# Mixture of experts, LoRA and two masked mixtures on one core: two buffers of gate and up weights for three

## The chip, the cores and the metric

The kernel runs on one core of a Trainium2 chip. The metric is the device time of one execution in microseconds, as the median of several runs. TensorE multiplies matrices, VectorE (DVE), ScalarE (ACT) and GpSimd (POOL) do elementwise work, and SyncE (SP) issues nearly all DMAs.

## The reference

Four residual layers on x (2 batches of 1024 tokens, 256 features, float32); c is `cond_8` (2 x 8):

```python
# layer 0: two of eight experts for each batch, by softmax(c), and a shared expert
mlp(x, g, u, d) = (gelu_tanh(x @ g) * (x @ u)) @ d           # g, u: 256 x 1024, d: 1024 x 256
x = x + sum_e w[b, e] * mlp(x, gate[e], up[e], down[e]) + mlp(x, shared_gate, shared_up, shared_down)
# layer 1: LoRA adapters, mixed by c
x = x + x @ W_base.T + b_base + 2.0 * sum_e c[b, e] * (x @ A[e].T) @ B[e].T
# layers 2 and 3: eight masked matrices, mixed by c
x = x + x @ (sum_g c[b, g] * weight[g] * mask).T + bias      # twice, each with its own weights
```

## The kernel before

**Tiling.** The inner dimension of an expert is cut into 8 chunks of 128. Each batch has three experts (shared, first, second), so there are 24 chunks for a batch and 48 in all, numbered c. For each chunk there are four blocks of 128 x 128 of up weights (U0, U1) and gate weights (G0, G1), and 128 x 256 of down weights. The tokens of a batch are two halves of 512.

**Numbers in two parts.** Each float32 operand is split into a rounded part (`high`, a cast by ScalarE) and the rest (`low`, a subtraction by VectorE), and each product is three matmuls (`three_passes`: high by high, low by high, high by low).

**Fewer products.** Chunks 0 and 1 (`PLAIN` = 2) are multiplied in the plain way. From chunk 2 on, GpSimd forms four sums of the weight blocks (`gate_up_sums`, lines 334 to 337: E1 and E3, then E2, then E4), and seven block products with sums of x replace eight. With four down products, each iteration c of the main loop on TensorE has 11 products, 33 matmuls, in this order: two first products (G0, E1), a down product of chunk c-2, two more (E2, G1), a down product of chunk c-1 (half 1 of the tokens, the first that needs `h_low` of that chunk and half), E3, two more down products, E4, U1. In some iterations from 28 on, products of the later layers are added (`later_layers`).

**Weights of a chunk.** `load_gate_up` on SP fills `gu_raw[:, c % WS]`, GpSimd writes the sums beside it, `gate_up_high` on ScalarE casts the seven blocks to `gu_high` (line 374), `gate_up_low` on VectorE subtracts (line 575) to `gu_low`, and TensorE waits for both (`gate_up_ready`). With WS = 3 the sums of chunk c are made three iterations ahead, when `h_low` of chunk c-4 is done, and the cast and the subtraction two iterations ahead. ScalarE's order in an iteration is `seed_y`, `hidden_high` twice, `take_t0`, `take_p5`, `gelu_step` 0, `down_high`, `gate_up_high`, then other work and `gelu_step` 1. VectorE's is `hidden_step` twice for chunk c-1, `down_low`, `hidden_low` twice (line 604), `recombine` (lines 610, 612), `gate_up_low`, and then the work of the later layers.

**The later layers' weights.** Sixteen matrices `g` (two layers of eight groups) are loaded by `load_g` into two buffers and added up on VectorE by `mix_term(n)` for group q = n // 2 and batch n % 2 (lines 636, 639). `mix_term(n)` stands in iteration `MIX_AT[n]`, behind `gate_up_low`:

```python
MIX_AT = (*range(5, 16), 16, 16, 17, 17, 18, 18, 19, 19, 20, 20, 23, 23, 30, 30, 31, 31, 32, 32, 33, 33, 34)
```

**SP's list.** Its DMAs are issued in the written order, and a wait holds back all that is behind it. `load_gate_up(c)` waits until the buffer's last chunk, c - WS, is cast and split; `load_down(c)` until chunk c-2's down weights are. After one turn (c = 3) the first two `g`, the second batch's x and eight small parameter loads follow. `load_g(q)` also waits until its buffer has been used.

Of the kernel before, what the change touches and what calls it, by code (L numbers as in the profile page):

```python
# [30 lines left out]
SHARED = EXPERTS  # L31
JOBS = 1 + TOP_K
CHUNKS = JOBS * CPE
ALL = BATCHES * CHUNKS
# [3 lines left out]
PLAIN = 2  # L38
# [2 lines left out]
U0, U1, G0, G1, E1, E3, E2, E4 = range(8)  # L41

R1, R2, R3, R4, R5, R6, R7, X01 = range(8)
WS = 3
DS = 2
GS = 2

# [30 lines left out]
def bass_moe_lora_masked_mixtures(nc, xT, cond, w_gate_up, w_down, w_base, lora_a, lora_b,  # L78
                                  mix, masks, bias1, biases, outT):
    with ExitStack() as ctx:  # L80
# [113 lines left out]
        up0_done = sem("up0_done")  # L194
# [52 lines left out]
        @block.sync  # L247
        def _(sp):
            def load_gate_up(c, expert):
                s = c % WS  # L250
                if c >= WS:
                    sp.wait_ge(guh_done, c - WS + 1)
                    sp.wait_ge(gul_done, c - WS + 1)
                sp.dma_start(gu_raw[:, s, 0:4, :].rearrange("p k n -> p (k n)"), w_gate_up[expert, c % CPE]
                             ).then_inc(gu_in[s], 16)

            def load_down(c, expert):
                s = c % DS
                if c >= DS:
                    sp.wait_ge(dnh_done, c - DS + 1)  # L260
                    sp.wait_ge(dnl_done, c - DS + 1)
                sp.dma_start(dn_raw[:, s, :], w_down[expert, c % CPE]).then_inc(dn_in[s], 16)

            def load_x0(k, t):
                sp.dma_start(xblock(0, k, t), xT[0, t, :, k, :]).then_inc(x0_in[k][t], 16)

            def load_g(q):
                if q >= GS:
                    sp.wait_ge(mix_done, BATCHES * (q - GS + 1))
                sp.dma_start(g[:, q % GS, :], mix[:, q, :]).then_inc(g_in[q % GS], 16)  # L270

            load_gate_up(0, SHARED)
            load_x0(1, 0)
            load_x0(1, 1)
            for k in range(KT):
                sp.wait_ge(x0_in[k][1], 16)
            load_gate_up(1, SHARED)
            load_down(0, SHARED)
            load_gate_up(2, SHARED)

            expert = [SHARED]
            for c in range(WS, ALL):
                if c % CPE == 0:
                    b, j = c // CHUNKS, c % CHUNKS // CPE
                    if c == CPE:
                        sp.wait_ge(pick_done, 1)
                    if j == 0:
                        expert.append(SHARED)
                    else:
                        expert.append(sp.value_load(pick_safe[0:1, b, j - 1:j], min_val=0, max_val=EXPERTS - 1))  # L290
                load_gate_up(c, expert[c // CPE])
                load_down(c - 2, expert[(c - 2) // CPE])
                if c == WS:
                    for q in range(GS):
                        load_g(q)
                    for t in range(HALVES):
                        sp.dma_start(x[:, 1, :, half(t)], xT[1, t]).then_inc(x1_in[t], 16)
                    for dst, src in ((la, lora_a), (lb, lora_b), (base, w_base), (m, masks), (bias, biases),
                                     (b1_row, bias1.unsqueeze(0).to_broadcast([P, HID]))):
                        sp.dma_start(dst[:], src).then_inc(small_in, 16)  # L300
                    for b in range(BATCHES):
                        sp.dma_start(lora_w[:, b:b + 1], cond[b].unsqueeze(1).to_broadcast([EXPERTS, RANK])
                                     ).then_inc(small_in, 16)
                for q in range(GS, TERMS):
                    if c == MIX_AT[BATCHES * (q - GS) + 1] + 4:
                        load_g(q)
            for c in range(ALL - 2, ALL):
                load_down(c, expert[c // CPE])
            for n in range(KT * HALVES):
                sp.wait_ge(final_out, n + 1)  # L310
                sp.dma_start(outT[0, n % KT, :, half(1 - n // KT)], y[:, n, :]
                             ).then_inc(stored, 16)
            for n in range(KT * HALVES):
                sp.wait_ge(final_out, KT * HALVES + n + 1)
                sp.dma_start(outT[1, n % KT, :, half(1 - n // KT)], last_y[n]).then_inc(final_stored, 16)
            sp.wait_ge(stored, 16 * KT * HALVES)
            sp.wait_ge(final_stored, 16 * KT * HALVES)

        @block.gpsimd
        def _(pool):  # L320
            steps = 0

            def step(ins):
                nonlocal steps
                steps += 1
                ins.then_inc(pool_step, 1)
                pool.wait_ge(pool_step, steps)

            def gate_up_sums(c):
                s = c % WS  # L330
                pool.wait_ge(gu_in[s], 16 * (c // WS + 1))
                if c >= PLAIN + 2:
                    pool.wait_ge(hl_done[1], c - PLAIN - 1)
                step(pool.tensor_tensor(gu_raw[:, s, E1:E3 + 1, :], gu_raw[:, s, U1:G0 + 1, :],  # L334
                                        gu_raw[:, s, U0:U0 + 1, :].to_broadcast([P, 2, P]), ALU.subtract))
                step(pool.tensor_tensor(gu_raw[:, s, E2, :], gu_raw[:, s, E1, :], gu_raw[:, s, G0, :], ALU.add))
                pool.tensor_tensor(gu_raw[:, s, E4, :], gu_raw[:, s, G1, :], gu_raw[:, s, E2, :], ALU.subtract  # L337
                                   ).then_inc(gusum_done, 1)

            step(pool.memset(eye[:], 0.0))  # L340
            step(pool.affine_select(out=eye[:], in_=eye[:], compare_op=ALU.not_equal, fill=1.0, base=0,
                                    pattern=[[-1, P]], channel_multiplier=1))
            for c in range(PLAIN, ALL):
                gate_up_sums(c)
                if c == PLAIN + 4:
                    pool.wait_ge(small_in, 16 * SMALL)
                    step(pool.tensor_scalar(lora_w2[:], lora_w[:], LORA_SCALING, 0.0, ALU.mult, ALU.add))
                    for b in range(BATCHES):
                        pool.tensor_scalar(la_w[:, b, :], la[:], lora_w2[:, b:b + 1], 0.0, ALU.mult, ALU.add
                                           ).then_inc(la_done, 1)  # L350
                    pool.tensor_tensor(diagonal(base[:].rearrange("p k n -> p (k n)")), diagonal(
                        base[:].rearrange("p k n -> p (k n)")), eye[:].unsqueeze(1).to_broadcast([P, KT, P]), ALU.add
                                       ).then_inc(base_done, 1)

        @block.scalar
        def _(act):
# [11 lines left out]
            def gate_up_high(c):  # L368
                s = c % WS
                if c >= PLAIN:  # L370
                    act.wait_ge(gusum_done, fast(c))
                    if c >= WS:
                        act.wait_ge(up0_done, c - WS + 1)
                    act.copy(gu_high[:, s, 1:8, :], gu_raw[:, s, 1:8, :]).then_inc(guh_done, 1)  # L374
                else:
                    act.wait_ge(gu_in[s], 16)
                    act.copy(gu_high[:, s, 0:4, :], gu_raw[:, s, 0:4, :]).then_inc(guh_done, 1)
# [121 lines left out]
            for c in range(PLAIN, ALL):  # L499
                seed_y(c)  # L500
                if c == PLAIN:
                    split_sum(0, 3)
                else:
                    hidden_high(c - 1, 1)
                    hidden_high(c - 1, 0)
                take_t0(c)
                take_p5(c)
                if c == PLAIN:
                    gate_up_high(3)
                gelu_step(c, 0)  # L510
                down_high(c)
                if c + 2 < ALL:
                    gate_up_high(c + 2)
                n = c - NEXT_X_FROM
                if 0 <= n < 3:
                    for t in range(HALVES):
                        act.wait_ge(x1_in[t], 16)
                    split_x(1, (R1, R2, R3)[n], xblock(1, (0, 1, 1)[n], (0, 0, 1)[n]))
                elif 3 <= n < 7:
                    split_sum(1, n - 3)  # L520
                later_layers(c)
                gelu_step(c, 1)
# [15 lines left out]
        def _(dve):  # L538
# [224 lines left out]
            for c in range(PLAIN, ALL):  # L763
# [8 lines left out]
                if c == CHUNKS + 1:  # L772
                    x1(0, *X1_ORDER[3])
                recombine(c)
                if c == PLAIN:
                    gate_up_low(3)
                if c + 2 < ALL:
                    gate_up_low(c + 2)
                if c == PLAIN:
                    choose_experts()  # L780
                for n in range(BATCHES * TERMS):
# [273 lines left out]
```

## Time and profile before

| | |
|---|---|
| median of 3 runs | 393.96 us (392.58 to 394.22) |
| profiled execution | 392.92 us, of which the span of the trace is 391.1 |
| TensorE busy | 385.8 us, 1724 matmuls |
| VectorE busy | 317.8 us |
| ScalarE busy | 259.3 us |
| GpSimd busy | 82.4 us |
| DMA, mean over the span | 74 GB/s |

The span is the time from the first to the last instruction of the trace; the profiled execution's own time is 1.8 us longer. Busy time is the sum of the instructions of an engine without waits. Matmuls overlap in the pipeline: one is recorded with 0.39 us but a new one starts every 0.227 us.

### The profile page before, as it was taken

The numbers are of one execution on the slowest core, as the hardware profiler recorded it, in microseconds if no ns is written. First come the engines' busy times: TensorE is split into PE (matmuls) and PEld (weight loads), VectorE is DVE, ScalarE is ACT, GpSimd is POOL, SyncE is SP. The second block draws the span as 40 slices with busy tenths as digits, with TensorE's granted clock in tenths as the row PEclk, the third lists the DMA queues.
The fourth block names the chain that finished last, engine by engine and source line by source line (L and its number), as shares of the span: only waits on it lengthen the run. The fifth ranks groups of instructions, "written<-read, shape, count | busy, mean of one in ns | idle before, by whom it ended". The sixth has DMA issues, their size and how long they took to land.

```text
span 391.1 us, 5869 instructions
## 1 busy us (share of the span) xinstructions
PE 385.8 (99%) x1724; PEld 317.4 (81%) x1724; DVE 317.8 (81%) x501; ACT 259.3 (66%) x471; POOL 82.4 (21%) x148
## 2 busy tenths in 40 slices
PE   8999999999999999999999999999999999999996
PEld 4887888888888888888888888888888888888885
DVE  4998888899899888888978878998997677667653
ACT  6777666767777766665677666577676666556644
POOL 0445212211311311221221122113112221110000
PEclk9999999999999999999999999999999999999999
DMA  5931212312312232221221123222111211100113
GB/s 188 336 109 55 67 42 72 98 48 68 92 58 67 70 107 67 83 94 42 77 72 42 40 55 96 67 67 82 40 40 49 59 58 41 41 15 14 42 54 134
DMA packets 19711, 28.83 MB, mean 74 GB/s; under 512 B 2656, under 2 KB 9184, under 8 KB 19680
## 3 DMA queue, kind: packets, MB, share of 16 engines
q1 hardware_dynamic: 19248, 27.93, 22.9%
q10 hardware_dynamic: 432, 0.53, 0.4%
q8 instruction: 14, 0.23, 0.2%
q14 instruction: 17, 0.14, 0.1%
HBM read 26.36 MB, written 2.10 MB: 73 GB/s over the span
## 4 chain that ended last, share of the span: by engine, by line
PE 91%; DMA 3%; SPq 3%; DVE 1%; issue 1%; POOL 0%; ACT 0%; POOLq 0%
PE acc L822 11%; PE acc L824 11%; PE acc L823 11%; PE gate L824 11%; PE gate L823 11%; PE gate L822 11%; PE up_even L824 4%; PE up_odd L824 4%; PE up_even L823 4%; PE up_odd L823 4%; PE up_even L822 4%; PE up_odd L822 4%; DMA gu_raw<-w_gate_up 2%; DMA x<-xT 1%; SPq L300 1%
## 5 line engine op out<-in xcount | busy, mean ns | idle before, releaser
L389 ACT ACTIVATE gelu<-gate 128x512 f32<-128x512 f32 x96 | 58.2, 607 | 55.2 <-PE gate L824 55.1
L334 POOL TENSOR_TENSOR gu_raw<-gu_raw 128x256 f32<-128x256 f32 x46 | 34.9, 759 | 257.7 <-DVE h_low L604 240.9
L822 PE MATMUL acc<-h_high,dn_high 128*128 128x512 f32 x192 | 75.0, 391 | 0.6 <-DVE h_low L604 0.5
L823 PE MATMUL acc<-h_high,dn_low 128*128 128x512 f32 x192 | 74.8, 389 | 0.0
L824 PE MATMUL acc<-h_low,dn_high 128*128 128x512 f32 x192 | 74.7, 389 | 0.0
L823 PE MATMUL gate<-xb_high,gu_low 128*128 128x512 f32 x190 | 73.9, 389 | 0.0
L824 PE MATMUL gate<-xb_low,gu_high 128*128 128x512 f32 x190 | 73.9, 389 | 0.0
L822 PE MATMUL gate<-xb_high,gu_high 128*128 128x512 f32 x190 | 73.9, 389 | 0.0
L610 DVE TENSOR_TENSOR gate<-gate,t 128x512 f32<-128x512 f32 x46 | 32.2, 700 | 31.8 <-ACT p L425 31.8
L575 DVE TENSOR_TENSOR gu_low<-gu_raw,gu_high 128x896 fp32r<-128x896 f32 (+1 forms) x48 | 52.3, 1090 | 0.5
L374 ACT CAST gu_high<-gu_raw 128x896 fp32r<-128x896 f32 x46 | 44.4, 964 | 0.3 <-POOL gu_raw L337 0.3
L822 PEld LDWEIGHTS acc<-h_high,dn_high 128*128 128x128 f32 x192 | 36.1, 188 | 8.5 <-issue 1.3
L824 PEld LDWEIGHTS acc<-h_low,dn_high 128*128 128x128 f32 x192 | 36.1, 188 | 7.5
L823 PEld LDWEIGHTS acc<-h_high,dn_low 128*128 128x128 f32 x192 | 36.1, 188 | 7.2
L823 PEld LDWEIGHTS gate<-xb_high,gu_low 128*128 128x128 f32 x190 | 35.7, 188 | 7.5
L822 PEld LDWEIGHTS gate<-xb_high,gu_high 128*128 128x128 f32 x190 | 35.7, 188 | 7.4
L824 PEld LDWEIGHTS gate<-xb_low,gu_high 128*128 128x128 f32 x190 | 35.7, 188 | 7.4
L604 DVE TENSOR_TENSOR h_low<-hidden,h_high 128x512 fp32r<-128x512 f32 x48 | 33.4, 695 | 2.5 <-ACT h_high L395 1.1
L600 DVE SCALAR_TENSOR_TENSOR hidden<-gelu,top_w,c 128x512 f32<-128x512 f32 x32 | 24.0, 749 | 13.5 <-ACT gelu L389 13.5
L395 ACT CAST h_high<-hidden 128x512 fp32r<-128x512 f32 x48 | 30.0, 625 | 4.1 <-DVE hidden L600 4.1
L824 PE MATMUL up_odd<-xb_low,gu_high 128*128 128x512 f32 x71 | 27.6, 389 | 0.0
L824 PE MATMUL up_even<-xb_low,gu_high 128*128 128x512 f32 x71 | 27.6, 389 | 0.0
(154 smaller groups left out, 674.0 us busy)
## 6 DMA issues: line engine op xcount, KB each, us to landing
gu_raw<-w_gate_up SPq DMA_DIRECT2D x48, 256.0 KB, 2.7
dn_raw<-w_down SPq DMA_DIRECT2D x48, 128.0 KB, 2.0
g<-mix SPq DMA_DIRECT2D x16, 256.0 KB, 2.9
x<-xT SPq DMA_DIRECT2D x2, 512.0 KB, 6.8
outT<-y SPq DMA_DIRECT2D x4, 256.0 KB, 2.0
x<-xT ACTq DMA_DIRECT2D x2, 256.0 KB, 4.4
x<-xT SPq DMA_DIRECT2D x2, 256.0 KB, 4.7
m<-masks SPq DMA_DIRECT2D x1, 512.0 KB
```

The lines of the kernel that those rows point to most:

```text
L300: sp.dma_start(dst[:], src).then_inc(small_in, 16)
L334: step(pool.tensor_tensor(gu_raw[:, s, E1:E3 + 1, :], gu_raw[:, s, U1:G0 + 1, :], gu_raw[:, s, U0:U0 + 1, :].to_broadcast([P, 2, P]), ALU. ...
L374: act.copy(gu_high[:, s, 1:8, :], gu_raw[:, s, 1:8, :]).then_inc(guh_done, 1)
L389: act.activation(gelu[:, t, :], (bank_x, bank_z)[t][:], ACT.Gelu_apprx_tanh).then_inc(gelu_done[t], 1)
L395: act.copy(h_high[:, c % 2, t, :], (bank_y[c % 2], hidden1)[t][:]).then_inc(hh_done[t], 1)
L575: dve.tensor_tensor(gu_low[:, s, first:last, :], gu_raw[:, s, first:last, :], gu_high[:, s, first:last, :].bitcast(F32), ALU.subtract).the ...
L600: dve.scalar_tensor_tensor(out[:], gelu[:, t, :], by, up[:], ALU.mult, ALU.mult).then_inc(hid_done[t], 1)
L604: dve.tensor_tensor(h_low[:, c % 2, t, :], (bank_y[c % 2], hidden1)[t][:], h_high[:, c % 2, t, :].bitcast(F32), ALU.subtract).then_inc(hl_ ...
L610: dve.tensor_tensor(bank_z[:], bank_z[:], t0[:], ALU.add).then_inc(z_seeded, 1)
L822: pe.matmul(out, w_high, v_high, start=start, stop=False, skip_group_check=True)
L823: pe.matmul(out, w_low, v_high, start=False, stop=False, skip_group_check=True)
L824: return pe.matmul(out, w_high, v_low, start=False, stop=stop, skip_group_check=True)
```

## The change

The buffers of gate and up weights become two, and everything that makes a chunk's weights ready moves: the load of chunk c waits for the split of chunk c-2, the sums for `h_low` of chunk c-2, and cast and subtraction of chunk c+1 stand in iteration c, where those of chunk c+2 stood. In the loop of SP the first turn is now c = 2, and the parameter loads stay behind turn 3. The cast waits for the last products of chunk c-2 in any case, as the buffer is theirs.

```diff
-WS = 3
+WS = 2
@@ SP
             load_gate_up(1, SHARED)
-            load_down(0, SHARED)
-            load_gate_up(2, SHARED)
@@
-                if c == WS:
+                if c == PLAIN + 1:
                     for q in range(GS):
                         load_g(q)
@@ GpSimd, gate_up_sums
-                if c >= PLAIN + 2:
-                    pool.wait_ge(hl_done[1], c - PLAIN - 1)
+                if c > PLAIN:
+                    pool.wait_ge(hl_done[1], c - 1)
@@ ScalarE, gate_up_high
-                    if c >= WS:
-                        act.wait_ge(up0_done, c - WS + 1)
+                    act.wait_ge(up0_done, c - WS + 1)
+                    if c < PLAIN + WS:
+                        act.wait_ge(up1_done, c - WS + 1)
@@ ScalarE, main loop
-                if c == PLAIN:
-                    gate_up_high(3)
                 gelu_step(c, 0)
                 down_high(c)
-                if c + 2 < ALL:
-                    gate_up_high(c + 2)
+                if c + 1 < ALL:
+                    gate_up_high(c + 1)
@@ VectorE, main loop
                 recombine(c)
-                if c == PLAIN:
-                    gate_up_low(3)
-                if c + 2 < ALL:
-                    gate_up_low(c + 2)
+                if c + 1 < ALL:
+                    gate_up_low(c + 1)
```

## Rows read from the trace of the kernel before

**Rows 1.** The page, part 1: busy us, share of the span, instructions.

```profile
PE 385.8 (99%) x1724; PEld 317.4 (81%) x1724; DVE 317.8 (81%) x501; ACT 259.3 (66%) x471; POOL 82.4 (21%) x148
```

**Rows 2.** TensorE's waits: us in total, times, longest.

```profile
PE acc L822 <- DVE h_low L604: 0.5, 1, 0.5
```

**Rows 3.** Windows: busy us by engine, PEclk (granted clock), DMA share, GB/s.

```profile
1.26:5.28 4.02, 4.02 (x9) 1.20 (x9) 0.63 (x2) 1.97 (x3) 0.22 (x1) 1.00 0.86 276
...
132.20:139.68 7.48, 7.48 (x34) 6.20 (x33) 6.67 (x11) 4.98 (x10) 1.66 (x3) 1.00 0.28 89
```

**Rows 4.** Timeline of TensorE, iteration 18: start us, duration us, instruction.

```profile
143.08 0.39 PE L822 MATMUL acc<-h_high,dn_high 128*128 128x512 f32 x1
```

**Rows 5.** Timeline of VectorE, iterations 17 and 18.

```profile
134.04 0.42 DVE L580 TENSOR_TENSOR dn_low<-dn_raw,dn_high 128x256 fp32r<-128x256 f32 x1
...
137.87 1.09 DVE L575 TENSOR_TENSOR gu_low<-gu_raw,gu_high 128x896 fp32r<-128x896 f32 x1
138.87 1.41 DVE L639 SCALAR_TENSOR_TENSOR mixed<-g,logits,mixed 128x512 f32<-128x512 f32 x2
140.20 0.75 DVE L600 SCALAR_TENSOR_TENSOR hidden<-gelu,top_w,c 128x512 f32<-128x512 f32 x1
...
141.85 0.69 DVE L604 TENSOR_TENSOR h_low<-hidden,h_high 128x512 fp32r<-128x512 f32 x1
```

**Rows 6.** Timeline of VectorE at the start (x2: two merged into one row).

```profile
10.40 0.69 DVE L575 TENSOR_TENSOR gu_low<-gu_raw,gu_high 128x512 fp32r<-128x512 f32 x1
...
24.46 2.85 DVE L575 TENSOR_TENSOR gu_low<-gu_raw,gu_high 128x896 fp32r<-128x896 f32 x2
...
29.57 0.68 DVE L604 TENSOR_TENSOR h_low<-hidden,h_high 128x512 fp32r<-128x512 f32 x1
```

**Rows 7.** Timeline of TensorE, iteration 3; in brackets idle time and its releaser.

```profile
26.37 0.39 PE L822 MATMUL gate<-xb_high,gu_high 128*128 128x512 f32 x1
...
30.39 0.47 PE L822 MATMUL acc<-h_high,dn_high 128*128 128x512 f32 x1 [0.46 <-DVE h_low L604]
```

**Rows 8.** Timeline of GpSimd, then of ScalarE, iteration 17.

```profile
135.21 0.74 POOL L334 TENSOR_TENSOR gu_raw<-gu_raw 128x256 f32<-128x256 f32 x1 [5.73 <-DVE h_low L604]
...
136.57 0.46 POOL L337 TENSOR_TENSOR gu_raw<-gu_raw 128x128 f32<-128x128 f32 x1
...
136.87 0.96 ACT L374 CAST gu_high<-gu_raw 128x896 fp32r<-128x896 f32 x1
```

**Rows 9.** Timeline of SP's DMA issues, iteration 17.

```profile
134.67 0.33 SPq L262 DMA_DIRECT2D dn_raw<-w_down  x1
135.06 0.42 SPq L270 DMA_DIRECT2D g<-mix  x1
```

**Rows 10.** The page's DMA: GB/s by slice; issues, KB, median us to landing.

```profile
GB/s 188 336 109 55 67 42 72 98 48 68 92 58 67 70 107 67 83 94 42 77 72 42 40 55 96 67 67 82 40 40 49 59 58 41 41 15 14 42 54 134
...
gu_raw<-w_gate_up SPq DMA_DIRECT2D x48, 256.0 KB, 2.7
dn_raw<-w_down SPq DMA_DIRECT2D x48, 128.0 KB, 2.0
```

**Rows 11.** Landing of `g` issued at 135.06, then of `gu_raw` at 135.71.

```profile
DMA to landing us min/median/max: 3.1/3.1/3.1
...
DMA to landing us min/median/max: 3.3/3.3/3.3
```

**Rows 12.** Landing of `gu_raw` issued at 7.58, then of `dn_raw` at 17.14.

```profile
DMA to landing us min/median/max: 4.2/4.2/4.2
...
DMA to landing us min/median/max: 6.1/6.1/6.1
```

**Rows 13.** Timeline of SP's DMA issues at the start.

```profile
9.01 0.92 SPq L270 DMA_DIRECT2D g<-mix  x2
...
17.14 0.37 SPq L262 DMA_DIRECT2D dn_raw<-w_down  x1
```

**Rows 14.** Timeline of ScalarE, iteration 2.

```profile
24.10 0.41 ACT L383 CAST dn_high<-dn_raw 128x256 fp32r<-128x256 f32 x1
```

**Rows 15.** Timeline of GpSimd, iterations 2 and 3, beside VectorE's `gu_low`.

```profile
24.77 1.59 POOL L334 TENSOR_TENSOR gu_raw<-gu_raw 128x256 f32<-128x256 f32 x1
...
27.70 0.46 POOL L337 TENSOR_TENSOR gu_raw<-gu_raw 128x128 f32<-128x128 f32 x1
```

## The prediction

> **What bounds the kernel now.** I read the engine table first. TensorE is busy 385.8 of 391.1 us, so idle time of another engine costs nothing until TensorE waits for it [rows 1]. The table of waits says where it ever did: the only wait in the loop is 0.5 us, for VectorE's `h_low` [rows 2]. Then I read one iteration as a stretch: iteration 17 (the pass of the loops with c = 17) runs from 132.20 to 139.68 us, and TensorE is busy for all 7.48 us of it [rows 3], which is 33 matmuls (the program's count) at 0.227 us. So the question is only: which signal to TensorE becomes late, and how much margin has it now?
>
> Two margins matter. First, the products of chunk c+1 need its `gu_low`. Second, inside iteration c+1 the down product of the chunk before, at 143.08 in iteration 18, that is 3.40 us after that iteration's first matmul at 139.68 [rows 3, 4], needs `h_low` of half 1. That `h_low` ends at 142.54 (141.85 + 0.69), 2.34 us after VectorE starts `hidden_step` at 140.20 [rows 5]. In the one case where TensorE did wait, `h_low` ended at 30.25 and the matmul began at 30.39, itself stretched from 0.39 to 0.47 [rows 4, 6, 7]; so I count 0.22 us from the end of `h_low`. The margin of VectorE in iteration 18 is 143.08 - 142.54 - 0.22 = 0.32 us. That is the number on which the forecast turns.
>
> **The change, part by part.**
>
> *Sum, cast and split one iteration later.* No work is added or removed. GpSimd waits for the `h_low` of chunk c-2 instead of c-4, so in iteration 17 it does at 135.21 the three sums it did before, but for chunk 18 instead of 20; they end at 137.03. ScalarE's cast started at 136.87 and no longer finds sums that are an iteration old: it starts at about 137.05, a slip of 0.18 [rows 8]. The cast takes 0.96, so `gu_low` starts at 138.04 instead of 137.87, and ends, 1.09 later, at 139.13 [rows 5, 8]. The first product that reads it is at 139.68 [rows 3]. 0.55 us are left, enough for the 0.22 of a wait. So in a normal iteration this costs nothing; the cover is thin, and the second rival below prices its loss. The added waits (`up0_done`, for two chunks `up1_done`) ask for the last products of chunk c-1, which TensorE has done before iteration c begins: nothing.
>
> *The SP queue.* SP runs its list in order. Turn c of its loop is: load gate and up of c, load down of c-2, then at some c load a group's matrix `g`. Before, the gate-and-up wait was for a chunk long split, so the turn ran early in iteration c-3, released by `dn_low` (134.04 + 0.42, then the issues at 134.67 and 135.06) [rows 5, 9]. Now turn c begins with a wait for the split of chunk c-2, and that ends in iteration c-3 too, but at its end: 139.13 by the sum above. Queued behind it are the down load and `g`. The weights have time: the down load is issued about as its iteration begins, its median landing is 2.0 us [rows 10], and its cast stands just before that of gate and up, which starts 4.67 us into iteration 17 [rows 8]; gate and up have a whole iteration. `g` has not, in seven cases. The load of group q stands in turn MIX_AT[2q-3]+4, so it runs in iteration MIX_AT[2q-3]+1, and `mix_term` first reads it in iteration MIX_AT[2q]. From the list these are the same iteration for q = 7, 8, 9, 10 (17 to 20) and 13, 14, 15 (31 to 33); elsewhere at least an iteration lies between. Within the iteration VectorE wants `g` right after `gu_low` and one other term: the very `gu_low` for which SP now waits.
>
> One event, worked for q = 7. `gu_low` ends at 139.13. SP issues 0.21 later, as after `dn_low`: gate and up at 139.34, down at about 139.75, `g` at about 140.15 (0.39 between issues, a little more with the register move ahead of each) [rows 5, 9]. `g` behind one load landed in 3.1 us, gate and up behind two in 3.3 [rows 11]. `g` now stands behind two: I take 3.3, landing at 143.45. (Bounds: 2.7 and 4.2, the median of gate and up and what one of these loads took in the full queue of the start [rows 10, 12].) The term begins at 143.5, and `hidden_step` 0.66 later (half of the 1.33 from 138.87 to 140.20 for two terms) [rows 5]: about 144.2 instead of 140.20, 4.0 late. Less the margin of 0.32, TensorE stalls 3.7 us in iteration 18, and nothing gives it back, since TensorE is full. What is late next: `h_low` now ends only 0.22 before its product, 0.32 later in the cycle than now; sums, cast and `gu_low` follow it, and the next event starts some 0.3 later. So a first event costs 3.7 and a following one 4.0: two runs (17 to 20, 31 to 33) give 2 x 3.7 + 5 x 4.0 = 27.4 us. By the bounds of landing, -0.6 to +0.9 each, 23 to 34.
>
> *The start.* Turn 3 now waits for the split of chunk 1, done at 11.09 [rows 6], so the first `g` is issued at about 12.1 instead of 9.01, and everything behind it moves by 3.1 us: down of chunk 2 from 17.14 to 20.2 [rows 13]. That down load took 6.1 us in the full queue [rows 12], landing at 23.24, and ScalarE cast it at 24.10 [rows 14]. Now it lands between 22.2 (the median) and 26.3 (6.1 again). I take 25.2: the shift of 3.1, less 1.1 for 384 KB that have drained by then at the 336 GB/s of the second slice [rows 10]. ScalarE's cast of chunk 3 is queued behind that cast: down 25.25 to 25.6, gate and up to 26.6, `gu_low` to 27.7, the first product of chunk 3 at about 28.0 instead of 26.37 [rows 7]: +1.6. Against this, `gu_low` of chunk 4 (half of 2.85 us on VectorE [rows 6]) leaves iteration 2, and the 0.5 us wait with its refill, 0.7, goes. Net +0.9, bounds -0.7 (down in time) to +2.
>
> *The three small operations behind GpSimd's sums of chunk 6* run in iteration 5, not 3. There they lie beside `gu_low`, as now; the margin of 0.55 covers the tenth or so. Nothing.
>
> Sum: 27.4 + 0.9 = 28.3 us. The profiled execution took 392.92 (span 391.1 and 1.8 around it), so 421.2; the median of the runs shown is 1.0 higher, so **422 us**. With the bounds, 414 to 431.
>
> **The rivals.**
>
> *The clock falls in the stalls* (price +14, some 436 us). Seven stalls of near 4 us are new; the longest idle time of TensorE in the loop is 0.5, and the granted clock reads 1.00 in it [rows 2, 3], so nothing here shows what it does. At the start, after 1.26 us with no work, nine matmuls took 4.02 us, 0.447 each, about twice 0.227, which is what the lower level, 1.2 GHz, would make of them, though the granted clock reads 1.00 there too [rows 3]. If each stall were followed by 4.0 us of that, 2.0 us of work would be lost each time, 14 in all. It decides if even half of the stalls do it.
> The Trainium skill ("TensorE: Matmul & The Clock Gate", HAM oscillation) says that waits for a DMA between bursts of matmuls can bring the gate back to half rate, burst after burst. By that rule this rival's 436 would be the time; no row here bears it out yet.
>
> *Every chunk's weights come late.* The chain hidden, sums, cast, split, product is now closed within an iteration. If GpSimd's sums took as long as those from 24.77, beside `gu_low` (1.59 for the first; 3.4 for the three to 28.16, instead of 1.82) [rows 8, 15], `gu_low` would be 1.6 later than I put it, and 0.33 of that is covered: 1.25 us in each of some 43 iterations, 54 us more, near 476. Against it: the sums keep their place in the iteration, where they take 1.82.
>
> *Not slower: `g` in time.* If SP passed its turn early all the same, as when the release is not the split that I name, `g` would land long before 139.8. Then only the start is left, -0.7 to +0.9: 393 to 395 us. It decides below 0.32 us of lateness of `hidden_step`; I find 4.0, and the order of the list speaks against it.
>
> **How the numbers follow.** Forecast 0.70, clock 0.17, every chunk late 0.07, `g` in time 0.06. The forecast's own range is 414 to 431; the clock rival may be half there, so the range reaches to 438; the other two, 0.13, stay outside, with the far end of the clock. About 0.5% is what a measurement here tells from no change. Of the 0.06, 0.02 is faster and 0.03 the same, the rest slower: 0.95.
>
> **What would show it.** In VectorE's waits, `mixed` waits for the DMA of `g` seven times, near 3.9 us each; in TensorE's, `acc` for `h_low` seven times, 3.5 to 4. Iterations 18 to 21 and 32 to 34 take 11.2 to 11.5 us, others 7.48. `g` of q = 7 is issued after `gu_low`, not after `dn_low`. At the start the down cast of chunk 2 waits for a DMA. A granted clock below 1.00 after a stall would favour the first rival; a wait of TensorE in each iteration the second; no wait for `g` the third. The prediction is wrong in size if `g` lands well off 3.3 us, or if the margin is not 0.32.

## The result, and the profile after

The changed kernel takes 427.83 us (median of 6 runs, 425.34 to 428.90), the kernel before 393.87: a ratio of 1.087 (95% interval 1.085 to 1.089). The forecast was 422, with a range of 414 to 438. The profiled execution took 425.34 us, with a span of 423.6, which is 32.5 more than before.

The page of the changed kernel (engine table; then, of the slices, TensorE's busy tenths and its granted clock), against [rows 1]:

```profile
span 423.6 us, 5871 instructions
...
PE 394.8 (93%) x1723; PEld 321.0 (76%) x1724; DVE 316.1 (75%) x501; ACT 264.3 (62%) x471; POOL 80.8 (19%) x148
...
PE   8989999999999687779999999676999999999996
...
PEclk9999999999999989899999999899899999999999
```

TensorE was full before. Now it has two dips, in slices 14 to 18 and 26 to 28, and in or just behind them its clock is below full. Its waits (us in total, times, longest), against the one of 0.5 us in [rows 2]:

```profile
PE acc L817 <- DVE h_low L601: 22.3, 7, 4.0
PE gate L817 <- issue: 1.6, 1, 1.6
```

Seven waits for `h_low`, 22.3 us in all. VectorE's own waits, in the same view, say what is late ahead of it:

```profile
DVE mixed L636 <- DMA g<-mix: 23.5, 6, 4.3
DVE gu_low L572 <- ACT gu_high L373: 8.8, 18, 2.4
...
DVE mixed L633 <- DMA g<-mix: 3.9, 1, 3.9
```

Six `mix_term` and one more (the first of a layer, another line) wait for the load of `g`: seven, 27.4 us together. SP's list shows why. Its rows for q = 7 in the changed kernel's timeline, against [rows 9]:

```profile
141.29 0.33 SPq L254 DMA_DIRECT2D gu_raw<-w_gate_up  x1
141.86 0.33 SPq L262 DMA_DIRECT2D dn_raw<-w_down  x1
142.25 0.42 SPq L270 DMA_DIRECT2D g<-mix  x1
```

Before, `g` was issued after `dn_low`, 2.86 us into iteration 17. Now it stands behind gate and up and down, and all three behind the end of `gu_low`. VectorE in the same stretch, against [rows 5] (in brackets the idle time and what ended it):

```profile
139.99 1.09 DVE L572 TENSOR_TENSOR gu_low<-gu_raw,gu_high 128x896 fp32r<-128x896 f32 x1 [0.47 <-ACT gu_high L373]
141.00 0.75 DVE L636 SCALAR_TENSOR_TENSOR mixed<-g,logits,mixed 128x512 f32<-128x512 f32 x1
145.49 0.75 DVE L636 SCALAR_TENSOR_TENSOR mixed<-g,logits,mixed 128x512 f32<-128x512 f32 x1 [3.74 <-DMA g<-mix]
146.16 0.75 DVE L597 SCALAR_TENSOR_TENSOR hidden<-gelu,top_w,c 128x512 f32<-128x512 f32 x1
...
147.81 0.68 DVE L601 TENSOR_TENSOR h_low<-hidden,h_high 128x512 fp32r<-128x512 f32 x1
```

`gu_low` ends at 141.08, `g` is issued 1.17 later and lands 3.2 us after its issue, the term begins at 145.49, and `h_low` ends at 148.49. TensorE, against [rows 4] (the third of these rows is the next iteration's stall):

```profile
144.53 0.39 PE L819 MATMUL gate<-xb_low,gu_high 128*128 128x512 f32 x1
148.65 0.47 PE L817 MATMUL acc<-h_high,dn_high 128*128 128x512 f32 x1 [3.73 <-DVE h_low L601]
...
160.46 0.47 PE L817 MATMUL acc<-h_high,dn_high 128*128 128x512 f32 x1 [2.46 <-DVE h_low L601]
```

The length of an iteration can be read between two `seed_y` copies of ScalarE, which follow TensorE's first product at once. By them the profiled execution's 32.5 us lie here: up to iteration 5, +1.0; iterations 5 to 17, +0.65 (from a closed chain of waits, worked out further below); 18 to 21, +17.0 (13.08, 10.24, 13.40 and 10.19 instead of 7.48 each); 32 to 34, +13.7 (12.65, 10.32, 13.20); everything else within 0.1. In this execution the long and short ones alternate, and that is the clock. Windows of the changed kernel (the column before the last two is the granted clock):

```profile
149.00:152.50 3.50, 3.50 (x10) 2.76 (x9) 2.02 (x4) 1.89 (x4) 1.29 (x3) 0.51 0.00 0
...
153.50:157.00 3.50, 3.50 (x17) 2.89 (x16) 0.13 (x1) 1.17 (x2) 0.00 (x0) 1.00 0.57 186
```

Behind the stall that ended at 148.65 the clock is at 0.5, the level of 1.2 GHz, for some 3.5 us: ten matmuls start where seventeen did later. So it is behind the waits of 3.73, 4.02, 3.29 and 3.82 us; behind those of 2.46, 2.43 and 2.55 it stays at 1.00. The start is longer too. ScalarE's down cast of chunk 2, against [rows 14], and TensorE's first product of chunk 3, against [rows 7]:

```profile
25.91 0.41 ACT L382 CAST dn_high<-dn_raw 128x256 fp32r<-128x256 f32 x1 [2.26 <-DMA dn_raw<-w_down]
...
28.38 0.47 PE L817 MATMUL gate<-xb_high,gu_high 128*128 128x512 f32 x1 [1.58 <-issue]
```

### The profile page after: what moved, and what is told of

The parts are those of the page before. It is cut to its first block, busy times and chain, and to the rows that moved or that the text cites. A ratio compares the mean times of both kernels' runs of the same rounds, so it can differ in the third digit from the quotient of the medians.

```text
span 423.6 us, 5871 instructions
## 1 busy us (share of the span) xinstructions
PE 394.8 (93%) x1723; PEld 321.0 (76%) x1724; DVE 316.1 (75%) x501; ACT 264.3 (62%) x471; POOL 80.8 (19%) x148
## 4 chain that ended last, share of the span: by engine, by line
PE 59%; DVE 14%; DMA 8%; issue 6%; POOL 4%; ACT 4%; SPq 3%; DVEq 0%; POOLq 0%; ACTq 0%
PE acc L817 7%; PE acc L819 7%; PE acc L818 7%; PE gate L817 6%; PE gate L819 6%; PE gate L818 6%; DMA g<-mix 6%; PE up_even L819 3%; PE up_even L818 3%; PE up_even L817 3%; ACT gu_high L373 3%; PE up_odd L819 3%; PE up_odd L817 3%; PE up_odd L818 3%; DVE hidden L597 3%
## 5 line engine op out<-in xcount | busy, mean ns | idle before, releaser
L817 PE MATMUL acc<-h_high,dn_high 128*128 128x512 f32 x192 | 77.4, 403 | 22.3 <-DVE h_low L601 22.3
L819 PE MATMUL acc<-h_low,dn_high 128*128 128x512 f32 x192 | 76.5, 398 | 0.0
L818 PE MATMUL acc<-h_high,dn_low 128*128 128x512 f32 x192 | 76.5, 398 | 0.0
L817 PEld LDWEIGHTS acc<-h_high,dn_high 128*128 128x128 f32 x192 | 37.2, 194 | 33.6 <-issue 26.1
L373 ACT CAST gu_high<-gu_raw 128x896 fp32r<-128x896 f32 x46 | 43.4, 943 | 7.8 <-POOL gu_raw L335 7.5
L819 PEld LDWEIGHTS acc<-h_low,dn_high 128*128 128x128 f32 x192 | 37.0, 192 | 8.0
L818 PEld LDWEIGHTS acc<-h_high,dn_low 128*128 128x128 f32 x192 | 37.1, 193 | 7.2
L636 DVE SCALAR_TENSOR_TENSOR mixed<-g,logits,mixed 128x512 f32<-128x512 f32 x28 | 20.7, 746 | 23.5 <-DMA g<-mix 23.5
L819 PE MATMUL up_even<-xb_low,gu_high 128*128 128x512 f32 x71 | 28.6, 403 | 0.0
```

The costliest lines, as they stand in the source:

```text
L636: dve.scalar_tensor_tensor(dst, g[:, q % GS, :], by, dst, ALU.mult, ALU.add).then_inc(mix_done, 1)
L817: pe.matmul(out, w_high, v_high, start=start, stop=False, skip_group_check=True)
L818: pe.matmul(out, w_low, v_high, start=False, stop=False, skip_group_check=True)
L819: return pe.matmul(out, w_high, v_low, start=False, stop=stop, skip_group_check=True)
```

## The experiments

Each ran beside the kernel before on the same chip. Two theories to start with: that seven late loads of `g` make the time, or that weights made ready one chunk ahead are late in themselves.

**Each `g` one turn earlier**, nothing else changed:

```diff
-                    if c == MIX_AT[BATCHES * (q - GS) + 1] + 4:
+                    if c == MIX_AT[BATCHES * (q - GS) + 1] + 3:
```

> The changed kernel, with the load of each g one turn of SP's list earlier (MIX_AT + 3 for + 4), nothing else. If the seven late loads of g are the cause, all seven stalls go, and the granted clock is 1.00 again: what is left is the start (+1.0) and the closed chain of iterations 11 to 17 (+0.7), so 395.5 us. If each chunk's weights are late whatever g does, it stays near 427. If the stalls go but the clock stays below 1, above 400.

395.04 us against 393.08, ratio 1.005 (1.004 to 1.006), granted clock 1.00. TensorE's waits in this kernel:

```profile
PE gate L817 <- issue: 1.8, 2, 1.6
```

No wait for `h_low` is left. One number in SP's list holds 32 of the 34 us. What remains is +1.1 at the start, +0.8 in iterations 11 to 18 and +0.2 in 34 to 37.

**Three buffers, all else of the change kept**: the sums, cast and split stay one chunk ahead, but SP's turn waits for a split that is an iteration older, and the early loads stand as before.

```diff
-WS = 2
+WS = 3
...
             load_gate_up(1, SHARED)
+            load_down(0, SHARED)
+            load_gate_up(2, SHARED)
```

> The changed kernel's schedule (sums, cast and split one chunk ahead) with three buffers and the start of the list as before. If the cause is that SP's turn waits for a late split, which only two buffers make necessary, the stalls go: 393.9 less the two early waits of the kernel before (1.1) plus the closed chain (0.7), 393.5 us. If sums, cast and split one chunk ahead are themselves too late, it stays well above 400.

393.38 us against 393.08, ratio 1.001 (1.000 to 1.002). The move of the sums, cast and split is not what costs 34 us; the second theory falls as the main cause. It isn't free either: iterations 12 to 18 take 7.56 to 7.64 us here as well, which eats what the start gains (iterations 3 and 4 take 7.48 instead of 8.23 and 7.84).

**`g` first in its turn** (behind the same wait, ahead of the two weight loads):

```diff
+                for q in range(GS, TERMS):
+                    if c == MIX_AT[BATCHES * (q - GS) + 1] + 4:
+                        sp.wait_ge(guh_done, c - WS + 1)
+                        sp.wait_ge(gul_done, c - WS + 1)
+                        load_g(q)
                 load_gate_up(c, expert[c // CPE])
...
-                for q in range(GS, TERMS):
-                    if c == MIX_AT[BATCHES * (q - GS) + 1] + 4:
-                        load_g(q)
```

> The changed kernel, with g issued ahead of the two weight loads of its turn, behind the same wait. The load starts 0.8 us sooner and has nothing ahead of it (landing 2.7 for 3.2), so VectorE is 1.35 us less late. Seven stalls of about 2.5 us remain. If the clock falls only behind the longer stalls (over 3 us in the changed kernel), it reads 1.00 now and the time is 415 us. If it falls behind any stall of 2 us, it stays below 0.98 and the time is 420 or more.

412.34 us, ratio 1.050 (1.048 to 1.051): 15 us less than the changed kernel. For q = 7, `g` is issued 0.07 us behind `gu_low` instead of 1.17, so 1.1 us sooner and not 0.8; VectorE's seven waits for `g` fall from 27.4 to 16.4 us. Neither half of the expectation came true: the stalls are 0.5 to 2.5 us, 13.5 in all, the time is below both, and the clock is 0.996 in each run. The first, second and last stall of this kernel, TensorE's timeline, then two windows:

```profile
147.43 0.47 PE L819 MATMUL acc<-h_high,dn_high 128*128 128x512 f32 x1 [2.53 <-DVE h_low L603]
...
157.29 0.47 PE L819 MATMUL acc<-h_high,dn_high 128*128 128x512 f32 x1 [0.47 <-DVE h_low L603]
...
282.96 0.47 PE L819 MATMUL acc<-h_high,dn_high 128*128 128x512 f32 x1 [2.49 <-DVE h_low L603]
```

```profile
148.50:151.50 3.00, 3.00 (x9) 2.35 (x8) 2.15 (x4) 1.17 (x2) 0.65 (x2) 0.50 0.00 0
...
158.00:161.00 3.00, 3.00 (x14) 2.46 (x14) 2.19 (x3) 1.54 (x3) 0.95 (x3) 1.00 0.00 0
```

The clock fell once, behind a wait of 2.53 us, and did not behind one of 2.49. The wait after the fall was only 0.47: while TensorE was slow, VectorE caught up.

**The kernel before, with only SP's wait added** ahead of each `g`:

```diff
                     if c == MIX_AT[BATCHES * (q - GS) + 1] + 4:
+                        sp.wait_ge(gul_done, c)
                         load_g(q)
```

> The kernel before, with one wait of SP ahead of each load of g: for the split that ends in the same iteration, as the list of the changed kernel has it. Everything else as before, no load ahead of g and the sums an iteration ahead. If the lateness of g alone makes the stalls, seven of about 2.1 us come, 15 us in all, 409 us, and the granted clock stays 1.00. If they need the shorter weights' chain too, it stays at 394.

406.51 us, ratio 1.033 (1.032 to 1.035). So the late `g` alone, in a kernel whose weights are two chunks ahead, makes the stalls: eight waits for `h_low`, 11.5 us (one of them the early one of [rows 2]). It is 2.5 less than I expected, as the waits are 1.4 to 1.9 us and not 2.1 (0.78 for one). The clock again did what I hadn't expected: in the profiled execution it fell once, behind a wait of 1.85 us, and not behind one of 1.87. TensorE's timeline, first and fourth of the seven stalls, then two windows:

```profile
144.97 0.57 PE L823 MATMUL acc<-h_high,dn_high 128*128 128x512 f32 x1 [1.85 <-DVE h_low L605]
...
174.10 0.47 PE L823 MATMUL acc<-h_high,dn_high 128*128 128x512 f32 x1 [1.87 <-DVE h_low L605]
```

```profile
145.50:148.50 3.00, 3.00 (x9) 2.32 (x8) 1.48 (x3) 1.62 (x3) 1.12 (x3) 0.50 0.13 39
...
155.50:158.50 3.00, 3.00 (x15) 2.45 (x14) 2.49 (x5) 1.77 (x4) 1.29 (x3) 1.00 0.18 44
```

**What the clock costs.** The changed kernel with matmuls of zeros inside the stalls (they add nothing to the bank), and the changed kernel again beside it:

```diff
+                if c in (18, 19, 20, 21, 32, 33, 34):
+                    for _ in range(14):
+                        pe.matmul(acc[0][1][:], zeros[:, 0:P], zeros[:, P:], start=False, stop=False,
+                                  skip_group_check=True)
                 down(c - 1, 1, (0,))
```

> The changed kernel, with 14 matmuls of zeros (3.2 us, adding nothing to a bank) ahead of the product that stalls, in the seven iterations with a stall. They lie inside the stall, so the wait for g is as long as before, but TensorE does not stand idle. If the falls of the granted clock are what the time has over the sum of the stalls, the clock reads 1.00 and the time is 423 us. If the clock costs nothing (the next stall gives back what it takes), it stays at 427.

> The changed kernel again, for comparison on the same chip: 427 us, granted clock 0.97 to 0.98.

423.14 us with the zeros (423.08 to 423.68, granted clock 1.00), 428.12 without (425.71 to 430.50, clock 0.967 to 0.978), 393.3 for the kernel before. TensorE's timeline and a window of the kernel with zeros:

```profile
144.09 3.19 PE L970 MATMUL acc<-zeros 128*128 128x512 bf16 x14
148.10 0.47 PE L817 MATMUL acc<-h_high,dn_high 128*128 128x512 f32 x1 [0.82 <-DVE h_low L601]
```

```profile
148.00:152.00 4.00, 3.90 (x17) 3.30 (x18) 3.02 (x5) 2.57 (x6) 1.66 (x3) 1.00 0.00 0
```

The product that stalls starts as late as ever, so `g` is as late; but TensorE has been busy, its clock stays at 1.00 and the median is 5.0 us lower. The seven iterations now take 11.60, 11.47, 11.67, 11.62, 11.18, 11.92 and 11.77 us: 28.9 over seven of 7.48. That is the price of the late loads alone.

The 5.0 us are not all lost in the stalls. The changed kernel was profiled twice, at 425.34 and at 430.50 us. The seven iterations take 1.9 us more than with the zeros in the first profile and 4.8 in the second, and the part up to iteration 5 takes 0.7 and 2.9 more. In the second the clock fell at the start too, 1.5 us after a wait of 2.24 us had ended. Two stalls of the second profile, with the windows behind them:

```profile
163.33 0.54 PE L817 MATMUL acc<-h_high,dn_high 128*128 128x512 f32 x1 [1.85 <-DVE h_low L601]
175.38 0.47 PE L817 MATMUL acc<-h_high,dn_high 128*128 128x512 f32 x1 [2.69 <-DVE h_low L601]
```

```profile
163.50:167.00 3.50, 3.50 (x9) 2.77 (x9) 1.94 (x4) 2.08 (x4) 1.48 (x3) 0.51 0.00 0
175.50:179.00 3.50, 3.50 (x16) 2.87 (x17) 2.52 (x4) 2.14 (x4) 1.54 (x3) 1.00 0.00 0
```

The clock fell behind the wait of 1.85 us and not behind that of 2.69. It fell at six of the seven stalls here, against four in the first profile. At the first, a wait of 3.83 us, it fell before the wait was over and stayed low for 6.8 us. The iterations of this execution do not alternate (14.30, 11.22, 10.45, 13.32 and 12.78, 12.26, 11.66).

**The start and the chain.** With each `g` a turn earlier, the first `g`, x and the small parameters moved one turn later:

```diff
-                if c == PLAIN + 1:
+                if c == PLAIN + 2:
```

> The changed kernel with each g one turn earlier, and the first two g, x of the second batch and the small parameters behind turn 4 of SP's list instead of turn 3, so that the weights of chunks 2 and 4 no longer stand behind them. If the start is lost to the late down load of chunk 2, the 2.0 us by which iteration 2 is longer go, and as iterations 3 and 4 stay at 7.5 us the start becomes 1.1 us shorter than in the kernel before: 393.1 us here, the same as before. If something else holds chunk 3's weights, it stays at 395.

394.26 us, ratio 1.003 (1.002 to 1.004), the first half of the expectation only. Iteration 2 takes 7.48 us instead of 9.34, so it was the down load of chunk 2 behind the others. But iterations 3 and 4 take 7.72 and 7.83: now the weights of the next turn stand behind the same loads (ScalarE's cast of chunk 3's down weights waits 0.65 us for its DMA). Then also the wait of GpSimd's sums for `h_low` dropped:

```diff
-                if c > PLAIN:
-                    pool.wait_ge(hl_done[1], c - 1)
```

> As the run with the small loads later, and GpSimd's sums of a chunk wait for its load alone, not for h_low of the chunk two before. If the 7.6 us of iterations 11 to 18 are the closed chain (h_low, sums, cast, split, term, hidden, h_low), they go back to 7.48 and 1.1 us with them: 392.0, below the kernel before by 0.3%. If they come from g or VectorE alone, it stays at 393. If the sums now fall beside VectorE's slow stretches, it is longer than that.

394.96 us, ratio 1.004 (1.003 to 1.005), and yet the chain is as I said. The `seed_y` copies of iterations 12 to 14 of this kernel, then those of 13 and 14 of the kernel with `g` a turn earlier:

```profile
96.76 0.57 ACT L410 COPY up_even<-gate 128x512 f32<-128x512 f32 x1 [0.76 <-PE gate L817]
104.24 0.57 ACT L410 COPY up_odd<-gate 128x512 f32<-128x512 f32 x1 [0.76 <-PE gate L817]
111.72 0.57 ACT L410 COPY up_even<-gate 128x512 f32<-128x512 f32 x1 [0.76 <-PE gate L817]
```

```profile
104.25 0.57 ACT L412 COPY up_odd<-gate 128x512 f32<-128x512 f32 x1 [0.76 <-PE gate L819]
111.85 0.57 ACT L412 COPY up_even<-gate 128x512 f32<-128x512 f32 x1 [0.79 <-PE gate L819]
```

7.48 here, 7.60 there (and 7.61 and 7.59 for iterations 12 and 13 in the kernel just before, which differs by this wait alone). The time is lost elsewhere: iterations 3 and 4 take 8.59 and 8.37, since the down load of chunk 3 makes ScalarE wait 1.40 us, and iterations 29 and 30 lose 0.2, where the sums now run beside VectorE (timeline of GpSimd, then of VectorE):

```profile
233.47 0.74 POOL L330 TENSOR_TENSOR gu_raw<-gu_raw 128x256 f32<-128x256 f32 x1 [6.15 <-DMA gu_raw<-w_gate_up]
...
233.62 0.87 DVE L575 TENSOR_TENSOR dn_low<-dn_raw,dn_high 128x256 fp32r<-128x256 f32 x1
234.41 0.94 DVE L599 TENSOR_TENSOR h_low<-hidden,h_high 128x512 fp32r<-128x512 f32 x1
```

`dn_low` takes 0.87 instead of 0.42 and `h_low` 0.94 instead of 0.69 [rows 5].

**Two attempts at a better kernel.** The last one with the small parameters another turn later (the edit below), and the three buffers from above with the same wait of the sums dropped:

```diff
+                if c == PLAIN + 3:
                     for dst, src in ((la, lora_a), (lb, lora_b), (base, w_base), (m, masks), (bias, biases),
```

> As the run in which the sums do not wait for h_low, and of the early loads the eight small parameters now stand behind turn 5 of SP's list, the first two g and x behind turn 4, so that the down weights of chunk 3 have less ahead of them. If the 2 us that iterations 3 and 4 lost there come from that load, they go, and the time is 392.3 us, 0.2 to 0.3% below the kernel before. If the small loads only hold up the next turn's weights instead, it stays at 394.

> Three buffers with cast and split one chunk ahead, and the sums as soon as their load is there. If the closed chain is all that the run with three buffers lost, iterations 11 to 18 take 7.48 and with the early waits of the kernel before gone it is 392.3 us. If the sums now slow VectorE's splits in some iterations, it is 393 or more.

393.24 us (ratio 1.001, 1.000 to 1.003) and 393.70 (1.002, 1.001 to 1.003), with 393.14 before. The first has no early stall any more (iterations 2 to 5 at 7.44 to 7.49), which gains 0.9 us, and loses 0.7 of it in iterations 19, 25, 27, 29, 30 and 43 (7.62, 7.64, 7.62 and such); in the first five of them `h_low` takes 0.95 to 1.26 us instead of 0.68, beside GpSimd's sums, and is late by 0.3 to 0.5. The second has iterations 11 to 18 at 7.48, as the chain demands, but iteration 4 still takes 8.36, so one early wait did not go, and five others are 0.06 to 0.13 longer. So two buffers need not cost anything that can be measured here; no version beat the kernel before.

## Why the prediction was right, and where it was wrong

**SP's list: right.** `g` is late in the seven cases named, for the reason named: issued 1.17 us behind `gu_low` (I had 1.02), landing in 3.2 to 3.5 (3.3). Undoing that one order gives back all but 2 us, and adding it to the kernel before makes the stalls.

**The size of an event: a little low.** Forecast 3.7 for a first one and 4.0 for a following one, 27.4 in all; with the clock held up they are 4.1, 4.0, 4.2, 4.1 and 3.7, 4.4, 4.3: 28.9. In the first run of events the margin of 0.32 was already eaten by the chain below when they began; in the second, where the chain had not built up, the first event is 3.7 as forecast. The kernel with the zeros, which has no loss to the clock, takes 29.8 us more than the kernel before, where the sum said 28.3.

**The clock: a rival that came true beside the forecast, at about a third of its price.** I gave it 0.17 and 14 us. The kernel with the zeros is 5.0 us faster in the median, and of what the two profiled executions have over it, 1.9 and 4.8 us lie in the seven iterations. Two parts of the 14 were wrong. A fall lasts about 3.5 us, 1.7 of work, and came at four of seven stalls in one execution and six in the other. And part of it is given back: while TensorE is slow, VectorE waits for the same load as ever, so the stall after that of 3.73 us is 2.46 instead of about 3.9. The Trainium skill ("TensorE: Matmul & The Clock Gate", HAM oscillation) says that a matmul kernel whose bursts wait for a DMA long enough is throttled at each wait and starts every burst at half rate. The first profile agrees behind the four waits of 3.29 us and more (0.50), and its waits of 2.43 to 2.55 left the clock at 1.00; but the second fell behind 1.85 us and not behind 2.69, so the length of the wait alone does not decide.

**The range: right in part by luck.** The result is 5.8 us above 422. Events and chain account for some 1.5 of that and the clock for up to 5.0, for which the sum had no term. The result lies within the forecast's own 414 to 431 because that left room for landings of 2.7 to 4.2 us, and the landings were 3.2 to 3.5. (The bounds as listed add up to 416 to 430, a little narrower than stated.)

**"In a normal iteration this costs nothing": wrong, by 0.7 to 1.0 us.** That step compared one iteration's slip of 0.18 with its margin of 0.55. But the slip comes round: `gu_low` late makes the term, `hidden_step` and `h_low` late, and `h_low` starts the next sums. One round of the changed kernel, from `h_low` of half 1 in iteration 14 to that in 15 (timelines of VectorE, GpSimd and ScalarE):

```profile
113.52 0.68 DVE L601 TENSOR_TENSOR h_low<-hidden,h_high 128x512 fp32r<-128x512 f32 x1
...
117.18 1.09 DVE L572 TENSOR_TENSOR gu_low<-gu_raw,gu_high 128x896 fp32r<-128x896 f32 x1 [0.47 <-ACT gu_high L373]
118.19 0.74 DVE L636 SCALAR_TENSOR_TENSOR mixed<-g,logits,mixed 128x512 f32<-128x512 f32 x1
118.85 0.68 DVE L550 TENSOR_TENSOR xb_low<-y,xb_high 128x512 fp32r<-128x512 f32 x1
119.45 0.74 DVE L597 SCALAR_TENSOR_TENSOR hidden<-gelu,top_w,c 128x512 f32<-128x512 f32 x1
...
121.11 0.69 DVE L601 TENSOR_TENSOR h_low<-hidden,h_high 128x512 fp32r<-128x512 f32 x1
...
114.34 0.74 POOL L332 TENSOR_TENSOR gu_raw<-gu_raw 128x256 f32<-128x256 f32 x1 [5.76 <-DVE h_low L601]
...
116.20 0.94 ACT L373 CAST gu_high<-gu_raw 128x896 fp32r<-128x896 f32 x1 [0.44 <-POOL gu_raw L335]
```

With one `mix_term` and one split of the second batch's x (`xb_low`), or with two terms, behind `gu_low`, the round takes 7.6 us, longer than TensorE's 7.48. So `h_low`, which ends 2.80 us into iteration 9 in the kernel before, creeps in the changed kernel from 2.88 there to 3.23 by iteration 13, past the 3.18 that its product allows (3.40 less 0.22), and stays there with iterations of 7.6. Three buffers with the same order have it too; sums without the wait for `h_low` don't. It is the second rival in small: its mechanism is there, but its price of 54 us needed slow sums, which did not come.

**The start: right in sum, by two misses that cancel.** +0.9 forecast, +1.0 measured in the first profile. The down cast of chunk 2 began at 25.91 (forecast 25.25) and the first product of chunk 3 at 28.38 (28.0), 2.0 late and not 1.6; and iterations 3 and 4 lost both their waits, 1.1 us, not the first alone with 0.7. The agreement is luck: with the same list the start cost +3.2 in the second profile, where the clock fell there, and +0.3 in the kernel with the zeros.

## What to carry to other kernels

A buffer that is taken away makes the queue that fills it wait later, and the price is paid by what stands behind that wait in the same queue: go through everything issued after it, and ask when each is first read. A margin measured in one iteration is not a margin if the signal it covers feeds its own next turn: add up the whole round and compare it with the bottleneck's iteration. And when a stall of TensorE is new, allow for a stretch at half clock behind it, less what the next stall gives back.

## What the runs showed of the hardware that I had not expected

The granted clock of TensorE fell from 1.00 to 0.50 for about 3.5 us (once 6.8) at stalls as short as 1.85 us, and not at others of 1.87, 2.55 and 2.69. It did not fall when matmuls of zeros filled most of the stall (0.999 to 1.00 in five executions). What decides for a stall near 2 us stays open; runs of one kernel differ in it, and so in time: the changed kernel's executions with a mean clock of 0.984 and 0.968 took 425.3 and 428.9 us.
